# Second cross attention: the parts of q and k are stored in opposite orders and both read back as runs of rows; one tile of experts fewer

### Which function is being tuned?

```python
def _L1_xattn_ref(q, k, v, Wq, bq, Wk, bk, Wv, bv, Wp, bp):     # q is x, k and v are ctx_1024
    N_HEADS = 16; EMBED = 256; HEAD_DIM = 16
    qh = q @ Wq.T + bq
    kh = k @ Wk.T + bk
    vh = v @ Wv.T + bv
    qh = qh.reshape(B, N_HEADS, Sq, HEAD_DIM)                    # a plain reshape: 16 tokens make a head
    kh = kh.reshape(B, N_HEADS, Skv, HEAD_DIM)
    vh = vh.reshape(B, N_HEADS, Skv, HEAD_DIM)
    scores = jnp.einsum('bhqd,bhkd->bhqk', qh, kh) * scale
    scores = jnp.where(causal, -jnp.inf, scores)
    attn = jax.nn.softmax(scores, axis=-1)
    out = jnp.einsum('bhqk,bhkd->bhqd', attn, vh).reshape(B, Sq, E)
    return out @ Wp.T + bp

def _L1_ffn_ref(x, Wg, W1, W2):                                  # 4096 tokens, 8 experts, two for each token
    probs = jax.nn.softmax(xt @ Wg, axis=-1)
    topw, topi = jax.lax.top_k(probs, 2)
    topw = topw / jnp.sum(topw, axis=-1, keepdims=True)
    combine = jnp.sum(jax.nn.one_hot(topi, E) * topw[..., None], axis=1)
    h = jax.nn.relu(jnp.einsum('nd,edf->enf', xt, W1))
    y = jnp.einsum('enf,efd->end', h, W2)
    return jnp.einsum('ne,end->nd', combine, y).reshape(B, T, D)
```

### What does the change do?

The three parts of k are stored in reverse order (part s in block 2 - s), those of q as before. q is then read back as blocks 0 to 2, 0 to 1 and 0, where it was block 0 three times, block 1 twice and block 2 once. k is read back as blocks 0 to 2, 1 to 2 and 2 (its parts 2, 1, 0; 1, 0; 0), where it was blocks 0 to 2, 0 to 1 and 0. The sizes of the transfers, their number and their order stay, and the six products are the same ones in another order. The fourth phase runs 71 tiles instead of 72.

```diff
-TILES1 = BATCH * TT * 2 + E1
+TILES1 = BATCH * TT * 2 + E1 - 1
...
                 def pack(b, name, slot, parts, raw):
 
+
                     for s in range(3):
-                        nc.sync.dma_start(scratch_q[b, slot, s].rearrange("(e c k) t -> c e (k t)", e=HD, k=FT),
+                        nc.sync.dma_start(scratch_q[b, slot, s if name == "q" else 2 - s].rearrange("(e c k) t -> c e (k t)", e=HD, k=FT),
                                           parts[:, s, :, :]).then_inc(S(name + "_store_x"), 16)
                     sp.wait_ge(S(name + "_store_x"), 48 * (b + 1))
                     rows = scratch_q[b, slot].rearrange("s (e c) t -> s e (c t)", e=HD)
                     at = 0
                     for n in (3, 2, 1):
-                        from_ = rows[0:n] if name == "k" else rows[3 - n:4 - n].broadcast_to([n, HD, H * T])
+                        from_ = rows[0:n] if name == "q" else rows[3 - n:3]
                         nc.sync.dma_start(raw[at:at + n * HD, :, :], from_).then_inc(S(name + "_load_x"), 16)
                         at += n * HD
```

### What does the profiler show before the change?

One profiled execution on the slowest core, in us unless ns is written; L12 is line 12 of the kernel. 1 busy time (PEld: TensorE's weight loads), 2 busy tenths in 40 slices (PEclk: granted clock), 3 DMA queues, 4 the chain that ended last, 5 costly groups with the idle time before them and its releaser, 6 DMA issues. The chain is left out here.

```text
span 3702.0 us, 50879 instructions
## 1 busy us (share of the span) xinstructions
PE 3002.4 (81%) x18272; PEld 2101.3 (57%) x18272; DVE 2369.5 (64%) x3996; ACT 1778.6 (48%) x4087; POOL 1265.5 (34%) x794
## 2 busy tenths in 40 slices
PE   5778888888888888876899998788888888737990
PEld 3344455555554444544588886556666666526980
DVE  3999999999989998995334333254554555523335
ACT  3566666666656666654233331224444434423435
POOL 2566565555555655551000000111221221232006
PEclk7988889988988898987799998789999999868995
DMA  2033333322223332322211112134344333324224
GB/s 73 30 62 63 69 60 69 69 57 46 58 61 69 64 69 60 66 54 37 75 35 35 35 35 80 48 74 99 90 102 102 94 97 90 84 97 138 77 71 136
DMA packets 286809, 261.76 MB, mean 71 GB/s; under 512 B 74426, under 2 KB 262354, under 8 KB 283490
## 3 DMA queue, kind: packets, MB, share of 16 engines
q1 hardware_dynamic: 280034, 240.68, 26.5%
q0 software_dynamic: 6528, 17.83, 1.5%
HBM read 180.19 MB, written 78.25 MB: 70 GB/s over the span
## 5 line engine op out<-in xcount | busy, mean ns | idle before, releaser
L710 POOL TENSOR_TENSOR hs<-u,b_all 128x1024 f32<-128x1024 f32 x256 | 606.7, 2370 | 543.7 <-DVE hs L485 346.1
L485 DVE TENSOR_TENSOR_SCAN hs<-dA,hs 128x1024 f32<-128x1024 f32 x256 | 678.1, 2649 | 64.8 <-ACT dA L584 42.6
L335 PE MATMUL bank<-hs,ident 128*128 128x512 f32 x1024 | 572.0, 687 | 3.6 <-DVE hs L496 3.6
L584 ACT ACTIVATE dA<-delta,w_A_log 128x255 f32<-128x255 f32 x1024 | 433.7, 506 | 82.3 <-DVE hs L485 81.9
L593 ACT ACTIVATE bank<-bank,nmaxC 128x256 f32<-128x256 f32 x512 | 227.9, 445 | 339.9 <-DVE nmaxC L506 339.8
L496 DVE TENSOR_TENSOR hs<-hs,bank 128x1024 f32<-128x1024 f32 x256 | 312.5, 1221 | 25.5 <-DVE hs L485 0.5
L335 PEld LDWEIGHTS bank<-hs,ident 128*128 128x128 f32 x1024 | 201.9, 219 | 169.4 <-issue 153.9
L944 PE MATMUL bank<-x2Tf,w 128*128 128x256 f32 x1024 | 246.3, 384 | 0.6 <-DMA w<-in_w 0.6
L1022 ACT ACTIVATE hid<-bank,w_b 128x256 f32<-128x256 f32 x256 | 107.0, 470 | 288.6 <-PE bank L944 288.4
L954 PE MATMUL bank<-w,hid 128*128 128x256 f32 x1024 | 240.8, 379 | 0.0
L1005 DVE SCALAR_TENSOR_TENSOR x_sumf<-bank,combM,x_sumf 128x256 f32<-128x256 f32 x224 | 97.7, 477 | 188.1 <-PE bank L954 188.1
(11 more groups left out here) (375 smaller groups left out, 6963.4 us busy)
## 6 DMA issues: line engine op xcount, KB each, us to landing
b_all<-scratch_b SPq DMA_DIRECT2D x64, 512.0 KB, 3.7
scratch_q<-q_parts SPq DMA_DIRECT2D x96, 128.0 KB, 2.0
q_packed<-scratch_q SPq DMA_DIRECT2D x96, 128.0 KB, 4.8
scratch_q<-k_parts SPq DMA_DIRECT2D x96, 128.0 KB, 7.2
k_packed<-scratch_q SPq DMA_DIRECT2D x96, 128.0 KB, 5.0
x_tile<-sorted_x SPq DMA_DIRECT2D x72, 128.0 KB, 2.1
sorted_y<-y_tile SPq DMA_DIRECT2D x72, 128.0 KB, 1.7
ctxT<-in_ctxT SPq DMA_DIRECT2D x32, 256.0 KB, 7.4
```

The source lines that it names most:

```text
L335: i = nc.tensor.matmul(Y[half].t[:, :], ident[:, :], flat(hs[(g - 1) % 3][:, 2 * half:2 * half + 2, :]), start=state == 0, stop=state == N ...
L485: nc.vector.tensor_tensor_scan(flat(h[:, :, :]), flat(dA[g % 2][:, :, :]), flat(h[:, :, :]), 0.0, ALU.mult, ALU.add).then_inc(S("scanned"), 1)
L584: i = nc.scalar.activation(dA[(g + 1) % 2][:, d, 1:], delta[b % 2][:, d, 1:], ACT.Exp, scale=A[:, d, (g + 1) % NS:(g + 1) % NS + 1])
L710: nc.gpsimd.tensor_tensor(hs[(g + 2) % 3][:, :, :], u[b % 2][:, :, :], b_all[:, (g + 2) % 8, :].unsqueeze(1).broadcast_to([P, DT, T]), ALU ...
```

### What were the times without the change?

| | before |
|---|---|
| median of 3 runs | 3698.33 us (3698.23 to 3708.99) |
| the profiled execution | 3703.28 us, span 3702.0 us |
| TensorE busy | 3002.4 us (81%) |
| VectorE busy | 2369.5 us (64%) |
| ScalarE busy | 1778.6 us (48%) |
| GpSimd busy | 1265.5 us (34%) |
| DMA | 261.76 MB, 71 GB/s over the span |
| third phase | about 2293 to 3295 us, in steady state 54.7 us for each batch |
| fourth phase | about 3295 to 3702 us, the loop over the tiles to about 3607 us |

### What was expected?

TensorE was taken as the bound around the changed loads, through its matmuls and VectorE's maxima. Drain 8.2, fill 1.9 and tile 3.5 us sum to 13.6 us, from 3698.3 to 3684.7 us; predicted 3685 us, range 3677 to 3692.

### What happened to the run time?

The kernel needs nearly the same time, 0.36% less.

| | before | after |
|---|---|---|
| median | 3701.45 us (20 runs, 3684.92 to 3719.06) | 3688.89 us (20 runs, 3673.52 to 3695.88) |
| ratio, 95% interval | | 0.9964 [0.9951, 0.9977] |
| span of the profiled execution | 3702.0 us | 3689.8 us |

The changed kernel is faster by 0.36% of 3701.45 us, 13.3 us, with an interval of 8.5 to 18.1 us; the two medians themselves are 12.6 us apart. That is clear of zero but small against the spread of the runs of one kernel, which is over 20 us from the lowest to the highest. So the medians say that there is a gain, and the traces have to say where it lies.

A forecast was written before the change was run, and what follows sets the result against it.

The forecast's parts named there:

- q's loads would get k's speed: Reads of q in the third phase: in k's form, q should be complete about 9.5 us earlier.
- steady state would gain nothing: Steady-state batches: VectorE's wait for q, 8.1 us each, only delays work that TensorE asks for later; no gain.
- the drain would give back 8.2 us: Drain: TensorE's 8.2 us wait for q's copy lies on the chain of waits and should all go.
- the fill would give 1.9 us: Fill: TensorE's projection, at 2408.29, can start only at about 2406.4, as it needs ScalarE's reciprocal; 1.9 us gained.
- the tile would give 3.5 us: Fourth phase: the dropped tile of experts saves one period, 3.5 us, since TensorE is the bound there.
- the two for q's loads: The terms for TensorE's waits for q: 8.2 us in the drain and 1.9 us in the fill.
- The fear on the other side: Steady state: q's dense loads collide with other transfers, holding TensorE up 1 us in each of 16 batches; 3701 us.

### Why was the prediction right, and where its parts were off?

**The main cause.** TensorE waited at the start and at the end of the third phase's pipeline for the second cross attention's q, because its three reads, of which two repeated 16 rows along a leading dimension (3 and 2 copies; the third read 16 rows once), took 16.7 us to bring 768 KB. As runs of rows the same bytes took 7.0 us, and the waits of TensorE for q's copy, 8.2 us in the drain and 4.1 us in the fill, were gone. The drain, from the bias of the last batch's k to the first load of the fourth phase, took 140.0, 138.0 and 140.0 us in the three kernels that load the last batch's q in the old form (before; the tile alone; the new form in the 14 batches between alone), and 127.9, 127.6 and 128.9 us in the three with a fast form there (the whole change; the new form in the first and last batch alone; six separate reads): means of 139.3 and 128.1 us, 11.2 us apart and with no overlap.

Not all of that reached the end. From batch 1 to the first load of the fourth phase the same two groups took 908.9, 913.8 and 915.9 us against 905.7, 905.4 and 908.0 us, 6.5 us apart in the mean: 11.2 us from the drain, less 4.8 us by which batches 5 to 15 were longer in the kernels with the fast load (see below). The medians agree: of the four kernels with 71 tiles that ran together, the two with the fast load at both ends took 3690.74 and 3687.59 us, the two without it 3695.72 and 3696.21 us, 6.8 us apart in the mean. The whole change was worth 13.3 us [8.5, 18.1]; the rest of it lies with the dropped tile of experts, whose phase was 5.4 us shorter in the mean, and in what differs from execution to execution.

**That q's loads would get k's speed: right.** The forecast was that q would be complete about 9.5 us earlier; it was 16.7 - 7.0 = 9.7 us. One reading behind it does not hold: the forecast took 15.19 us as the time of the last read alone and called all three reads repeating. VectorE waits for the three together, so the row tells only when all had landed, and the last read has one copy and repeats nothing. In the drain the old reads ran for long at 55 GB/s and below; in the new form they reached 250 to 353 GB/s in eight of the 40 slices. These are the two kernels' DMA lines in 40 slices, before from 3203 to 3221 us and after from 3208 to 3221 us:

```profile
DMA  4000304653122691211412121111101000000000
GB/s 155 18 0 0 55 0 109 127 164 55 55 55 73 232 332 55 55 55 36 109 55 73 36 73 36 71 57 55 55 36 57 34 36 18 36 18 18 25 11 0
```

```profile
DMA  8410294990992929056772000020000000000000
GB/s 312 151 50 0 50 277 151 353 302 0 252 151 50 353 50 353 0 76 208 255 243 72 28 0 0 0 50 0 0 0 0 0 0 0 0 0 0 0 0 0
```

One tenth in this line is a share of 10 to 20% of 16 engines, about two or three engines at work, and so it stands for much of the old load. The Trainium skill's page "DMA: Bandwidth & Descriptors", in "Rules for kernel authors", has the rule for it: an outermost dimension of size c below 16, such as "a leading zero-stride broadcast of c copies", confines the transfer to at most c engines. The trace agrees in the size of that share, and the kernel with six reads of 16 rows each bears it out: with the very same rows read as often, q took 7.9 us.

**That steady state would gain nothing: right.** With the new form in the 14 batches between the first and the last alone, and the dropped tile, the kernel took 2.6 us less than before, ratio 0.9993 [0.9978, 1.0007]. VectorE had waited 8 us for q in each batch, but the next thing that it does waits for ScalarE's reciprocal, and so the wait only changed its name. What the forecast did not have is that steady state was 4.8 us longer in the mean in the kernels with a fast load in the first batch.

**That the drain would give back 8.2 us: the right mechanism, a term too small.** It gave 11.2 us by the means above. The forecast took the wait alone and left out what the wait did to TensorE's clock. Windows over before's wait and the work behind it, then over a busy stretch of the same batch after (columns: stretch, length, busy time of PE, PEld, DVE, ACT, POOL, granted clock, DMA share, GB/s):

```profile
3213.30:3221.50 8.20, 0.00 (x1) 0.01 (x1) 1.35 (x3) 0.85 (x3) 0.00 (x0) 0.76 0.09 35
3221.50:3227.90 6.40, 6.40 (x52) 4.62 (x52) 3.46 (x16) 0.98 (x2) 0.00 (x0) 0.51 0.00 0
```

```profile
3216.30:3221.70 5.40, 5.40 (x78) 4.57 (x77) 3.69 (x17) 3.14 (x7) 0.00 (x0) 1.00 0.01 3
```

After 8.2 us without work TensorE ran 6.4 us at 0.51 of full speed, the lower of its two levels (1.2 GHz); without the wait it did more matmuls (78 instead of 52) in 5.4 us, at 1.00. The start of these 52 matmuls and the group that follows them, before and then after (timeline):

```profile
3221.50 0.29 PE L1222 MATMUL bank<-k_packed,q_packed 96*128 96x128 bf16 x1 [8.23 <-DVE q_packed L1475]
...
3227.93 0.88 PE L1253 MATMUL bank<-probsX,Vb 128*32 128x256 f32 x16
```

```profile
3218.07 0.22 PE L1222 MATMUL bank<-k_packed,q_packed 96*128 96x128 bf16 x1
...
3221.70 0.88 PE L1253 MATMUL bank<-probsX,Vb 128*32 128x256 f32 x16
```

From the first to the second of these places it took 6.4 us before and 3.6 us after, so the clock cost 2.8 us, and 8.2 + 2.8 = 11.0 us lies close to the 11.2 us measured. The Trainium skill's page "TensorE: Matmul & The Clock Gate" says in its Part 1 that an idle array falls back to half rate and that activity releases it; the trace agrees.

**That the fill would give 1.9 us: right at the place named, and worth nothing at the end.** TensorE's projection for the grouped attention, which also needed ScalarE's reciprocal, began at 2404.15 instead of 2408.29 us, and 2.24 us of these 4.14 us had been there before the fill: 1.9 us. It then took 1.99 us instead of 3.52 us, again since no wait lay ahead of it that lowered the clock:

```profile
2408.29 3.52 PE bank L181 x8
```

```profile
2404.15 1.99 PE bank L181 x8
```

(The first is before, the second after.) By the next batch the kernels with the fast load in the first batch were 3.7 us ahead (51.6 to 51.7 us against 55.3 to 55.5 us). But batches 1 to 5 together took 223.0, 223.0 and 221.3 us in the three kernels with the fast load and 222.2, 222.7 and 222.6 us in the three with the old one. In the mean of the three (222.4 and 222.5 us) the gain of the fill was given back within three batches. In these three TensorE's busy time was 144.9, 145.0 and 142.7 us with the fast load and 139.8, 141.6 and 141.7 us with the old one, for the same matmuls: more of them ran at the lower clock.

**Steady state moves by up to 11 us with TensorE's clock, and the form of the loads in it isn't the reason.** In some batches the clock falls to 1.2 GHz while the projection of q runs, which the chain of waits goes through. Two batches of the changed kernel, one of 54.7 and one of 56.3 us:

```profile
2699.69 1.78 PE bank L173 x8
```

```profile
2754.39 3.29 PE bank L173 x8
```

The granted clock was 1.00 over the first of these stretches and 0.52 over the second. That is 1.5 us of the 1.6 us between the batches. In the profiled execution of before no batch from the fifth on took longer than 54.8 us; in that of after, five of the last ten took 56.2 to 56.3 us. But the kernel with the tile alone, whose loads of q are the old ones, had four such batches among the last five. The stretch from batch 5 to 15 took 553.2 us both with the tile alone and with the new form between the ends, and 554.8 us both with the whole change and with the new form at the ends alone, so the form in these batches made no difference. The load of the first batch may have: in the three kernels with the old form there the stretch took 546.7, 553.2 and 553.2 us, in the three with a fast one 554.8, 554.8 and 557.8 us, 4.8 us apart in the mean and with no overlap. With one trace of each kernel that is a hint and not shown; what decides in which batches the clock falls stays open.

**That the tile would give 3.5 us: right as a period, and unresolved as a median.** The loop has one period of 3.46 us fewer. The fourth phase took 405.6 us before and 398.9 to 401.5 us in the five kernels with 71 tiles, 5.4 us less in the mean. The five kernels with 71 tiles differ by 2.6 us among themselves, and there is one trace of 72 tiles, so the 1.9 us beyond the period are not resolved. The tile alone measured 5.2 us less, with an interval from 0.7 us slower to 10.7 us faster.

**The sum.** 8.2 + 1.9 + 3.5 = 13.6 us was forecast and 13.3 us measured; the forecast of 3685 us started from a median of 3698.3 us in 3 runs, which was 3701.45 us in 20, and 3688.89 us was measured. The agreement is partly luck: by the traces, the drain gave 11.2 us, the fill nothing in the end, the fourth phase 5.4 us, and steady state took 4.8 us, about 12 us in all. Errors of several us in the terms partly cancelled: the two for q's loads were 10.1 us together, and 6.5 us reached the end. The fear on the other side, that dense loads hold up TensorE by 1 us in each batch, did not come about: the kernel with them between the ends alone was not slower.

### What carries over to other kernels?

A transfer that repeats a block along a leading dimension of 2 or 3 can be slower by a factor of two than the same bytes as runs of rows, or as separate reads of 16 rows. Look at the DMA's busy share while it runs alone: one or two tenths say that few engines work.

An engine's idle time in steady state (here VectorE's 8 us in each of 14 batches) was worth nothing, and the same load in the last batch shortened the drain by 11.2 us. Take each end of a pipeline as a stage of its own, and ask which engine on the chain stands there.

A wait of TensorE costs more than its length when slow matmuls follow it. Read the granted clock in the stretch behind the wait and add what it costs (here 2.8 us behind 8.2 us). A gain upstream can also be lost again downstream by the clock, so compare whole stretches and not only the place of the change (here 11.2 us in the drain, and 6.5 us over the phase).

### What did the runs show of the hardware that was not expected?

Reading the same 128 KB of DRAM three times over costs hardly more than reading three different blocks: with q's repeats as separate reads, q was complete 7.9 us after the first of six issues, and 7.0 us after the first of three issues as runs of rows. The six issues alone took 2.64 us, the three 1.26 us.

TensorE's clock moves the time almost as much as this change did: over the six traces ten batches of steady state took from 546.7 to 557.8 us. An otherwise identical batch took 54.7 or 56.3 us according to whether one projection of eight matmuls ran in 1.78 or 3.29 us, and a gain of 3.7 us in the fill was gone three batches later in the mean.
